# A perceiver block in eight stages: five program blocks rewritten as one, with the context's normalisation shared by GpSimd and ScalarE

## The edit

The whole path becomes one block: every piece of every stage has a fixed place in its engine's queue (`PLACES`) and, where it writes PSUM, a fixed bank (`PLACED`), in place of the two tables of times and the banks derived from them. Pieces of one stage, tile or batch can stand between those of others. The context's normalisation is divided: GpSimd takes the first two groups of a batch (eight tiles), and ScalarE the last two (five tiles), one activation for a tile, with a bias of minus mean times deviation that GpSimd prepares. Beside this, the row normalisation of the decoder goes from VectorE to ScalarE. The self-attention scores use four groups of 32 rows in place of two groups of 64 and a masked copy of the queries. The value projection writes half of the columns. The messages' second projection becomes transposes of the first. The feed-forward weights are summed first, so that one product a tile is left where there were two. The mask of the context scores is one bf16 matmul for a group of tiles in place of one for each tile. The memory keys and values of all layers are computed in two and eight pieces. The experts run in two pairs of tiles. In the cut below a line that is only "..." marks what is left out.

```diff
-PERIOD, SKEW = 47.8, 4.0
-AT = {
-    "PE": {"memory": 2.6, "turn1": 5.2, "project": 7.1, "values": 9.1, "causal": 10.7, "scores": 11.9, "turn": 18.2,
...
-XSTEP = 10.99
-XAT = {
-    "PE": {"l_turn": -23.5, "l_qkv": -21.6, "q_turn": -14.3, "qk0": -10.3, "qk1": -8.8, "l_scores": -6.8,
...
+PLACES = {
+    "mem_kp": (31, 59),
+    "mem_vp": (23, 1, 4, 0, 46, 56, 49, 39),
...
+    "c_spread": (60, 64, 298, 297, 318, 317, 346, 347, 391, 392, 397, 402, 414, 415, 428, 427),
...
+    "c_normed": (44, 41, 153, 155, 164, 168, 180, 181, 199, 200, 207, 204, 219, 218, 229, 221),
...
+PLACED = {
+    "mem_kp": "02",
+    "mem_vp": "71006017",
...
+def late(p, i, g):
+    return PLACES[p][i * SHAPE[p][1] + g]
...
+            elif p == "values":
+                bank = take(pe, od, p, i, g)
+                after(pe, od, "hT1", i, g)
                 for b in range(2):
                     for a in range(2):
-                        last = nc.tensor.matmul(bank[L * a:L * a + L, 512 + P * b:512 + P * b + P], hT[:, t, L * b:L * b + L],
-                                                A[:, A_V:A_V + P], start=True, stop=True)
+                        last = nc.tensor.matmul(bank[L * a:L * a + L, L * b:L * b + L], hT[:, g, L * b:L * b + L],
+                                                wa[i % 2][:, A_V + L * a:A_V + L * a + L], start=True, stop=True)
...
-            elif piece == "scores":
-                bank = held(od, "project", l, t)
-                pe.wait_ge(s["q_groups"], n)
-                pe.wait_ge(s["k_groups"], n)
-                for g in range(2):
-                    for b in range(2):
-                        for p in range(2):
-                            rows, at = slice(64 * p, 64 * p + 64), 512 * p + 256 * g
-                            last = nc.tensor.matmul(bank[L * b:L * b + L, at:at + 256], q2[rows, t, g, L * b:L * b + L],
-                                                    kblk[rows, t, b, :, :], start=False, stop=True, skip_group_check=True)
...
+            elif p == "causal":
+                bank = take(pe, od, p, i, g)
+                if (i, leads(od, p, i, g)) == (0, True):
+                    pe.wait_ge(s["cb_loaded"], 16)
+                for r in range(4):
+                    last = nc.tensor.matmul(bank[:, 512 * r:512 * r + 256], causal, it64, start=True, stop=True)
+                done(last, p)
+            elif p == "scores":
+                bank = held(od, p, i, g)
+                after(pe, od, "k_groups", i, g)
+                for b in range(2):
+                    for r in range(4):
+                        rows = slice(32 * r, 32 * r + 32)
+                        last = nc.tensor.matmul(bank[L * b:L * b + L, 512 * r:512 * r + 256], qk[rows, g, 0, L * b:L * b + L],
+                                                kblk[g][rows, b, :, :].rearrange("p g q -> p (g q)"), start=False, stop=True,
+                                                skip_group_check=True, tile_position=(32 * r, L * b))
+                done(last, p)
...
-            def along(t, w):
-                pe.wait_ge(am["v2_taken"] if w else am["G_taken"], nth(t, 2))
-                pe.wait_ge(am["un_taken"] if w else am["un_half"], nth(t, 1))
-                for i in range(2):
-                    bank = pt[:, 512 * i:512 * i + 512] if w == 0 else small[i][:, :]
-                    last = nc.tensor.matmul(bank, hT[:, t, :], uvT[:, w, 512 * i:512 * i + 512], start=True, stop=True)
-                last.then_inc(am["un_ps"], 1)
...
+            elif p in ("m_along0", "m_along1"):
+                bank, w = take(pe, od, p, t, 0), int(p[-1])
+                after(pe, od, "m_u%d" % w, t)
+                for j in range(8):
+                    last = nc.tensor.transpose(bank[:, P * j:P * j + P], ut[t][:, w, j, :], ident)
+                done(last, p)
...
+            elif p == "f_mm":
+                bank = take(pe, od, p, t, 0)
+                after(pe, od, "f_turned", t)
+                if leads(od, p, t, 0):
+                    after(pe, od, "ff_sum", 0)
+                done(nc.tensor.matmul(bank[:, 0:P], hT[:, t, :], ffc[:], start=True, stop=True), p)
...
-            elif piece == "c_scores":
-                bank = x_take(pe, piece, i, g)
-                x_wait(pe, "c_turned", n + 1)
-                x_wait(pe, "qk0_taken", t + 1)
-                x_wait(pe, "qk1_taken", t + 1)
-                x_wait(pe, "mask_ready", 1)
-                for j, c in enumerate(CG[g]):
-                    part = bank[:, P * j:P * j + P]
-                    nc.tensor.matmul(part, notm[:, P * c:P * c + P], sel[:, i, :], start=True, stop=True)
-                    last = nc.tensor.matmul(part, xnT[n % 3][:, P * j:P * j + P], qp[:, i, :, :].rearrange("p h q -> p (h q)"),
-                                            start=False, stop=True, skip_group_check=True)
...
+            elif p == "c_scores":
+                bank = take(pe, od, p, i, g)
+                after(pe, od, "c_turned", i, g)
+                after(pe, od, "qk0_taken", t)
+                after(pe, od, "qk1_taken", t)
+                if leads(od, p, i, g):
+                    after(pe, od, "x_consts", 0)
+                w = P * width(g)
+                nc.tensor.matmul(bank[:, 0:w], notm[:, i, :], sel[:, P * CG[g][0]:P * CG[g][0] + w], start=True, stop=True)
+                for j, c in enumerate(CG[g]):
+                    last = nc.tensor.matmul(bank[:, P * j:P * j + P], xnT[n % 3][:, P * j:P * j + P], columns(qp[t][:, k, :, :]),
+                                            start=False, stop=True, skip_group_check=True)
...
-        def c_normed(pool, b, g):
-            shape, tiles = [P, width(g), D], c_tiles(g)
-            part = xh[b % 3][:, tiles, 0:D]
-            if b >= 3:
-                x_wait(pool, "sum_ctx", 4 * (b - 3) + 4)
-            pool.wait_ge(s["c_moments"], 4 * b + 4)
-            nc.gpsimd.tensor_tensor(part, cx[b % 2][:, tiles, :], mvx[:, b, tiles, 0].unsqueeze(2).to_broadcast(shape),
-                                    ALU.subtract).then_inc(s["c_center"], 1)
-            pool.wait_ge(s["c_power"], b + 1)
-            pool.wait_ge(s["c_center"], 4 * b + g + 1)
-            nc.gpsimd.tensor_tensor(part, part, rsx[:, b, tiles].unsqueeze(2).to_broadcast(shape), ALU.mult).then_inc(s["c_scale"], 1)
...
+            elif p == "c_spread":
+                if i >= 3:
+                    after_all(act, od, "sum_ctx", i - 3)
+                elif i in (1, 2):
+                    after(act, od, "x_clear", 0)
+                after(act, od, "c_power", i)
+                for c in CG[g + 2]:
+                    last = nc.scalar.activation(xh[i % 3][:, c, 0:D], cx[i % 2][:, c, :], ACT.Identity, scale=rsx[:, i, c:c + 1],
+                                                bias=mrx[:, i, c:c + 1])
+                done(last, p)
...
+            elif p == "c_power":
+                after_all(pool, od, "c_moments", i)
+                step(pool, "pool_step", nc.gpsimd.tensor_tensor(rsx[:, i, :], mvx[:, i, :, 1], par[:, 0:1].to_broadcast([P, CT]), ALU.add))
+                step(pool, "pool_step", nc.gpsimd.tensor_tensor(rsx[:, i, :], rsx[:, i, :], par[:, 1:2].to_broadcast([P, CT]), ALU.pow))
+                step(pool, "pool_step", nc.gpsimd.tensor_tensor(mrx[:, i, :], mvx[:, i, :, 0], rsx[:, i, :], ALU.mult))
+                done(nc.gpsimd.tensor_scalar(mrx[:, i, :], mrx[:, i, :], -1.0, None, ALU.mult), p)
+            elif p == "c_normed":
+                shape, tiles = [P, w, D], c_tiles(g)
+                part = xh[i % 3][:, tiles, 0:D]
+                if i >= 3:
+                    after_all(pool, od, "sum_ctx", i - 3)
+                elif i in (1, 2):
+                    after(pool, od, "x_clear", 0)
+                after(pool, od, "c_power", i)
+                step(pool, "pool_step", nc.gpsimd.tensor_tensor(part, cx[i % 2][:, tiles, :], mvx[:, i, tiles, 0].unsqueeze(2).to_broadcast(shape),
+                                                                ALU.subtract))
+                done(nc.gpsimd.tensor_tensor(part, part, rsx[:, i, tiles].unsqueeze(2).to_broadcast(shape), ALU.mult), p)
...
         with nc.Block() as block:
             @block.sync
             def _(sp):
-                def fast():
...
+                open_sp(sp)
+                either(sp, lambda: sp_few(sp), lambda: sp_whole(sp))
...
-        with nc.Block() as block:
-            block.sync(x_sp)
...
-        with nc.Block() as block:
-            @block.sync
...
-        with nc.Block() as block:
-            block.tensor(e_pe)
-            block.scalar(e_act)
-            block.vector(e_dve)
```

More of the change, by code:

```diff
@@ L42 @@
 A_COLS = A_N1 + 6
-B_Q, B_K, B_V, B_O = (i * P for i in range(4))
-B_N2 = 4 * P
+B_Q, B_O = 0, P
+B_N2 = 2 * P
 B_COLS = B_N2 + 1
@@ L86 @@
[L86 to L93, removed]
+LAYERED, LAYERED5, TILED, BATCHED, GROUPED, EXPERT, PAIRED = (LAYERS, T), (LAYERS + 1, T), (T, 1), (B, 1), (B, 4), (E, PAIRS), (PAIRS, 1)
@@ new lines @@
+PLACED = {
```

(211 more changed lines are left out.)

2628 lines of the change are left out of this document (1323 added, 1305 removed), and 13 rows, old and new, of the table PLACES.

## What the kernel has to compute

```python
x = x + decoder(norm(x), ctx[:, :32], seg)      # 4 layers: self-attention (16 heads of 8, rope, causal),
                                                # cross-attention over 32 context rows, gated MLP of 512
n = norm(x)                                     # ternary messages, 16 groups of rank 64
u, v = n @ U.T * s, n @ V.T * s
q = sigmoid(einsum(u, v))                       # 64 x 64 for each batch and group
x = x + (einsum(q, v) @ U + einsum(q, u) @ V) * s
n = norm(x); x = x + n @ W.T + pooled(n) @ disha
n = norm(x)                                     # cross-attention, 2 heads of 64, over all 1601 context rows
lat, c = layernorm(n), layernorm(ctx)           # and the 64 rows of x itself; masked keys drop out
q, k, v = rms(lat @ Wq), rms(concat(c, lat) @ Wk), concat(c, lat) @ Wv
x = x + softmax(mask(q @ k.T)) @ v @ Wout + bout
x = x + attention(norm(x))                      # self-attention as in the decoder
x = x + experts(norm(x))                        # 8 experts of 512; each row sums the 2 with the highest gate
```

## Where the time went without the edit

| what | value |
|---|---|
| three runs | 647.74, 650.45, 652.47 us |
| span of the profiled execution | 650.8 us |
| TensorE matmul busy | 546.3 us (84%) |
| VectorE busy | 370.4 us (57%) |
| GpSimd busy | 263.1 us (40%) |
| ScalarE busy | 232.9 us (36%) |
| causal mask, one 128x512 bf16 matmul (L570, between 50 and 240 us) | 380 ns |
| values of self-attention (L561, the same stretch, 12 tiles) | 7.8 us |
| subtraction and multiplication of the context on GpSimd (L1156, L1160) | 28.9 and 28.2 us |

### Its profile

One profiled execution on the slowest core, in us unless ns is written; L12 is line 12 of the kernel. 1 busy time (PEld: TensorE's weight loads), 2 busy tenths in 40 slices (PEclk: granted clock), 3 DMA queues, 4 the chain that ended last, 5 costly groups with the idle time before them and its releaser, 6 DMA issues. The chain is left out here.

```text
span 650.8 us, 13787 instructions
## 1 busy us (share of the span) xinstructions
PE 546.3 (84%) x5334; PEld 430.4 (66%) x5334; DVE 370.4 (57%) x957; ACT 232.9 (36%) x544; POOL 263.1 (40%) x350
## 2 busy tenths in 40 slices
PE   0899998999999984999748998889898965859997
PEld 0666966876776683677736787668686754636676
DVE  4566576666667662555543767665654653734332
ACT  1356456545635641322213433223222321432210
POOL 3561364156146212055524576936739312400000
PEclk9999999999999996999867989595777976978999
DMA  5601011010710003001110001011000000000000
GB/s 173 231 2 30 18 50 30 17 50 2 249 43 1 3 3 133 3 7 47 53 52 1 1 1 51 1 51 52 1 1 1 1 0 3 1 1 1 0 2 17
DMA packets 8648, 22.51 MB, mean 35 GB/s; under 512 B 1248, under 2 KB 4216, under 8 KB 8320
## 3 DMA queue, kind: packets, MB, share of 16 engines
q1 hardware_dynamic: 8576, 21.54, 9.9%
HBM read 21.28 MB, written 0.26 MB: 33 GB/s over the span
## 5 line engine op out<-in xcount | busy, mean ns | idle before, releaser
L823 POOL TENSOR_TENSOR rstd<-ss,par 128x1 f32<-128x1 f32 x52 | 28.7, 551 | 97.4 <-ACT sq L675 97.3
L1212 PE MATMUL sc<-rope,pr 128*128 128x128 f32 x208 | 59.4, 373 | 0.0
L1426 POOL TENSOR_TENSOR rk<-rk,par 128x8 f32<-128x8 f32 (+1 forms) x32 | 45.7, 1429 | 2.7
L1212 PEld LDWEIGHTS sc<-rope,pr 128*128 128x128 f32 x208 | 36.6, 221 | 8.4
L1349 DVE TENSOR_TENSOR sd<-sc,rk 128x512 f32<-128x512 f32 (+1 forms) x32 | 18.9, 591 | 39.6 <-PE sc L1212 15.8
L1284 ACT ACTIVATE pr<-pt 128x512 f32<-128x512 f32 (+1 forms) x32 | 16.5, 516 | 60.6 <-PE pt L1201 60.5
L1227 PE MATMUL pt<-xh,sd 128*128 128x130 f32 x208 | 33.6, 323 | 1.5 <-ACT sd L1288 1.5
L1201 PE MATMUL pt<-xw,pr 128*128 128x128 f32 x208 | 34.8, 314 | 0.0
L692 ACT ACTIVATE pr<-sd 128x1024 f32<-128x1024 f32 (+1 forms) x36 | 31.2, 867 | 8.5 <-DVE sd L770 7.2
L1227 PEld LDWEIGHTS pt<-xh,sd 128*128 128x128 f32 x208 | 31.9, 237 | 2.3 <-issue 2.1
L1201 PEld LDWEIGHTS pt<-xw,pr 128*128 128x128 f32 x208 | 31.1, 224 | 1.8 <-issue 0.4
(11 more groups left out here) (255 smaller groups left out, 1376.2 us busy)
## 6 DMA issues: line engine op xcount, KB each, us to landing
cx<-ctx_in SPq DMA_DIRECT2D x8, 768.0 KB
we<-we_in SPq DMA_DIRECT2D x8, 514.0 KB, 8.6
wc<-wc_in SPq DMA_DIRECT2D x4, 768.5 KB, 6.2
wa<-wa_in SPq DMA_DIRECT2D x5, 387.0 KB, 3.0
wb<-wb_in SPq DMA_DIRECT2D x4, 256.5 KB, 4.1
uvT<-uvT_in SPq DMA_DIRECT2D x1, 1024.0 KB, 4.8
uv<-uv_in SPq DMA_DIRECT2D x1, 1024.0 KB, 6.8
xw<-xw_in SPq DMA_DIRECT2D x1, 323.0 KB
```

The lines of the kernel that those rows point to most:

```text
L823: nc.gpsimd.tensor_tensor(rstd[:, t:t + 1], ss[:, t:t + 1], par[:, 1:2], ALU.pow).then_inc(s[piece], 1)
L1212: last = nc.tensor.matmul(part, xnT[n % 3][:, P * j:P * j + P], qp[:, i, :, :].rearrange("p h q -> p (h q)"), start=False, stop=True, skip ...
L1426: nc.gpsimd.tensor_tensor(rk[:, n, 0:2 * w], rk[:, n, 0:2 * w], par[:, 1:2].to_broadcast([P, 2 * w]), ALU.pow).then_inc(xm[piece], 1)
```

## Measured

Faster: a run takes 18.6% less time than it did.

The changed kernel takes 528.66 us (median of four runs, 524.75 to 531.27) beside 651.46 us for the kernel before in the same session: a ratio of 0.814, with a 95% interval from 0.808 to 0.820. That is 123 us less. The ratios leave out slow runs, those over 1.5% above the fastest run of the same kernel: one of 663.96 us among the four before, which is still counted in the median of 651.46 us, and two of 663.87 and 665.35 us of the kernel before in a later session. The forecast was 538 us, with a range from 500 to 585.

The account below looks back on a forecast made before the run. TensorE was taken to bound the kernel, busy 546.25 of 651 us. From 650 us, minus 40 (idle time), 30 (clock) and 39 (removed work) gave about 540; the forecast was 538 us, range 500 to 585.

Parts of the forecast that it names:

- Idle time, minus 40: TensorE idles about 105 us, partly at the seams between blocks; half of 80 us comes back, minus 40 us.
- Removed work, minus 39: TensorE's mask, score, value, second-projection and feed-forward matmuls: minus 15, minus 10 and about 14 us.
- the term of the mask: Context mask: 104 matmuls costing 25.0 us become 32 wider ones costing about 10, minus 15 us.
- The other 24 us: Scores on four row groups, minus 10 us; half value columns, transposes and single feed-forward product, about 14 more.
- Clock, minus 30: Four slow stretches where TensorE was granted 0.63 to 0.87 reach full clock if its queue stays fed: minus 30 us.
- GpSimd does not bound the kernel: Splitting the context's normalisation takes GpSimd off the context's start, but GpSimd does not bound; no gain was priced.
- The slower side: Fixed in-order queues: differing real durations let late pieces block four engines, idle time grows, about 670 us; slower 0.03.

## Afterwards

### Why the prediction was right, and where it was not

The time was forecast as 538 us and came out at 528.66, from 651.46. The sum of the prediction was 40 us from TensorE's idle time, 30 from its clock and 39 from removed work, 109 in all. In the two profiled executions, whose spans differ by 128 us, the same three came to 42, an estimated 37, and the 49 that are left.

**The main cause is that TensorE, which bounds the kernel, is kept supplied by pieces of several stages at once.** The idle time and the clock together are 79 of the 128 us, less the parts at the start and at the mask that are told below. The transposes with which the messages, the feed-forward and the experts begin stood behind 16.7 us of idle time before, and behind none after. With the same instructions in one block, but each queue sorted by stage, they stand behind 9.6 us again, and the kernel takes 657.5 us: TensorE idles 143 us in place of 62, and the same matmuls keep it busy 510 us in place of 460, at a mean clock of 0.864 in place of 0.971. That run is an upper bound of what mixing is worth, because the order inside a stage and the PSUM banks were not made anew. Other parts of the change, each undone alone in the changed kernel, cost 37 us (the mask), 15 us (the normalisation) and 16 us (other matmul work). These need not add up: the mask's padding alone, put into the kernel before, was worth 14 us there and 34 us in the changed kernel. If they did add, some 55 us of the 123 would be left for the mixing and for what was not undone alone (the row normalisation on ScalarE, the memory keys and values in pieces, the experts in pairs of tiles); that is argued, not shown.

**Idle time, minus 40: the size was right, its place only in part.** TensorE's idle time fell from 104.5 to 62.4 us, by 42. The prediction kept the start as it was and let half of the rest of the idle time come back. But in the first 50 us the idle time fell from 19.4 to 11.9 us, as it does with the queues sorted by stage (11.3 us), so this part is not the mixing: the longest wait there is 10.3 us in place of 15.8. Behind the first 50 us it fell by 34.6 us, where 40 were forecast. That the two nearly make up for each other is luck.

**Removed work, minus 39: the term of the mask had the wrong cause and was too small.** It was priced at 15 us, as 25.0 us for 104 mask matmuls less about 10 for fewer, wider ones. With one mask matmul for each tile again, on 128 rows, the kernel takes 532.02 us: their number is worth 3.4 us, within the noise. What counts is that the change also pads the contraction of these matmuls with zeros, from 8 rows to the 128 of the scores, which the prediction did not price: with one mask matmul for each tile on 13 rows the time is 565.95 us, 34 us more than on 128. At full clock a mask and its scores take 0.575 us with 13 rows, as they did before with 8, and 0.335 us with 128. So the row of the score matmuls fell from 59.4 to 29.2 us without any edit of theirs, and mask and scores together, counted once where they overlap in time, from 72.2 to 31.4 us. The step failed where it took a group of matmuls at its own row's price, and did not ask what it does to the group beside it. The other 24 us were sized well by the rows: attention scores fell from 21.9 to 13.8 us, and values, second projection and feed-forward by 4.8, 6.6 and 2.2, 21.7 us in all; put back together they added 25.5 us of busy time, but 15.8 us of time.

**Clock, minus 30: about the size, its cause in part open.** The prediction multiplied the busy time of four slow windows by the missing share of the clock. Over all windows this gives an estimated 49 us before and 12 after, 37 us less. The prediction put the slow clock down to TensorE starving, and counted among its 31 us the 13.6 us of the window 440:480, although TensorE is busy there for 36.8 of 40 us. In the changed kernel with a mask matmul of 13 rows for each tile, a window with TensorE busy 37.5 of 40 us is granted 0.62, and with 128 rows the same window is busy 34.7 us at 0.83. So part of what was put down to starving went with the short-row matmuls. How large that part was in the kernel before stays open: with the mask padded there, the window 440:480 rose from 0.63 to 0.86, but the mean clock only from 0.906 to 0.909. For the ends of stages the cause stood: sorted queues bring gaps and slow clock back in mostly the same slices. The changed kernel still has 0.86 and 0.80 between 320 and 400 us.

**"GpSimd does not bound the kernel": wrong for the changed one.** It was judged by its 40% share before. With all 13 context tiles on GpSimd again the time is 544.10 us, 15.4 us more; GpSimd is then busy 35.9 of 40 us in one window, and its share of the chain of work that ended last is 19% in place of 10%; the context's transposes wait 6.8 us for it in place of 3.6, so the direct wait is only a small part of the loss. In the kernel before they had waited 12.5 us for it. Giving five of 13 tiles to ScalarE therefore carries part of the gain in this order. In that run the places of the two extra groups were chosen beside the others, so a better order might lose less.

**The slower side did not happen.** The prediction's way to a slower result was a fixed order that real durations upset, with more idle time and about 670 us; the changed kernel idles less. More idle time did come when the order was disturbed: with each queue sorted by stage the idle time was 143 us and the kernel took 657.5 us.

### What to carry to other kernels

When one engine bounds a chain of stages, price the seams by its idle time, and expect mixing stages to give back both idle time and the slow clock around it; but an order made for the mixture, taken apart, lost all of it here. Before pricing a group of matmuls by its busy row, look at the start-to-start distance in the timeline: short-row matmuls between full ones make their neighbours' rows long, and the zero padding to 128 rows cost the mask's own row nothing here (23.6 us beside 25.3). An engine with a 40% share can hold the kernel up once the others are packed more tightly, so read its share in the stage where it works.

### What the runs showed of the hardware

A matmul of 13 rows between matmuls of 128 rows costs 0.24 us more than the same matmul padded to 128 rows (0.575 against 0.335 us for a mask and its scores at full clock), and the weight load that ran 0.12 us ahead of the padded matmul runs 0.01 us ahead of the short one. Its own row does not tell: 243 ns on average against 227. And a high busy share of TensorE in the profile does not mean a high clock: 37.5 of 40 us busy with such pairs went with a granted clock of 0.62, a mixture of 1.2 and 2.4 GHz.
